# Gathering the rows of a routed tile one tile ahead, and a token list made by one-hot matmuls, in an adaLN block with a top-1 mixture of experts

## What was changed

Two parts. (1) POOL's `body` for tile i gathers the h rows of tile i + 1, as soon as PE has transposed those of tile i, and ahead of the scatter of tile i - 1; the gather of tile 1 stands before the loop, and the separate one behind the loop is gone. (2) The list of token numbers is ordered by tile (two columns of 128 for each tile, 50 in all) and stays on chip. DVE writes for each token its place as a high part (which half tile) and a low part (which row), both as one-hot rows, and PE sums over the 32 chunks the product of the one-hot low part with the one-hot high part times the token's number, which is taken as a multiple of 128 and a rest: 64 matmuls with 50 columns, in four shared steps of 16. The bounds of the tiles are found two steps earlier. The table in DRAM, its fill, the 32 scatters, the read-back and the two transposes are gone.

```diff
         def body(...):                              # POOL, routed stage
-            at = pool.snap(pool.to_reg(e * (T // P) + (i - first) * SUB))
-            pool.wait_ge(s["h_transposed"], i)
+            at, after = pool.snap(pool.to_reg(i * SUB - SUB)), pool.snap(pool.to_reg(i * SUB))
+            pool.wait_ge(s["h_transposed"], i + 1)
             apart_on_pool(nc, g, 9)
-            nc.gpsimd.tensor_copy(index_h[:], g.ids[:, ds(at, SUB)]).then_inc(s["index_h_ready"], 1)
-            pool.wait_ge(s["index_h_ready"], i)
+            nc.gpsimd.tensor_copy(index_h[:], g.ids[:, ds(after, SUB)]).then_inc(s["index_h_ready"], 1)
+            pool.wait_ge(s["index_h_ready"], i + 1)
             apart_on_pool(nc, g, 10)
             gather("h_rows", index_h, rows, "rows_in")
             pool.wait_ge(s["x_ready"], i)
             apart_on_pool(nc, g, 11)
             scatter()
             pool.wait_ge(s["x_rows_out"], SUB * 16 * i)
             apart_on_pool(nc, g, 12)
-            nc.gpsimd.tensor_copy(index_x[:], index_h[:]).then_inc(s["index_x_ready"], 1)
+            nc.gpsimd.tensor_copy(index_x[:], g.ids[:, ds(at, SUB)]).then_inc(s["index_x_ready"], 1)
...
         # POOL, attention and shared stage
-        pool.wait_ge(s["slots_ready"], 1)
-        for c in range(CHUNKS):
-            scatter_tokens(c)
-        pool.wait_ge(s["scattered"], 16 * CHUNKS)
-        pool.sem_inc(s["scattered_all"], 1)
...
+        def find_slots():                           # DVE, end of it
+            order.step(nc.vector.tensor_copy(g.slots[:], top[:]))
+            order.step(nc.vector.tensor_scalar(g.slots[:], g.slots[:], P.bit_length() - 1, None,
+                                               ALU.logical_shift_right))
+            order.step(nc.vector.tensor_copy(g.high[:], g.slots[:]))
+            order.step(nc.vector.scalar_tensor_tensor(g.low[:], g.high[:], -float(P), top[:], ALU.mult, ALU.add))
+        def mark_high():
+            wide = [P, CHUNKS, HALVES]
+            route_order.step(nc.vector.tensor_tensor(g.high_is[:], number[:, 0:HALVES].unsqueeze(1).broadcast_to(wide),
+                                                     g.high[:].unsqueeze(2).broadcast_to(wide), ALU.is_equal))
+        def mark_parts():
+            wide = [P, CHUNKS, HALVES]
+            nc.vector.tensor_tensor(g.chunk_at[:], g.high_is[:], chunk_value.unsqueeze(2).broadcast_to(wide), ALU.mult
+                                    ).then_inc(s["parts_ready"], 1)
+            nc.vector.tensor_scalar(g.part_at[:], g.high_is[:], part_value, None, ALU.mult).then_inc(s["parts_ready"], 1)
+        def mark_low(n):
+            wide = [P, PART, P]
+            cols = slice(n * PART, (n + 1) * PART)
+            nc.vector.tensor_tensor(g.low_is[:, cols], number.unsqueeze(1).broadcast_to(wide),
+                                    g.low[:, cols].unsqueeze(2).broadcast_to(wide), ALU.is_equal
+                                    ).then_inc(s["low_ready"], 1)
...
+        def list_tokens(n):                         # PE
+            pe.wait_ge(s["low_ready"], n + 1)
+            if n == 0:
+                pe.wait_ge(s["parts_ready"], 2)
+            for c in range(n * PART, (n + 1) * PART):
+                nc.tensor.matmul(rows_ps[:, 0:HALVES], g.low_is[:, c], g.chunk_at[:, c], start=(c == 0), stop=False)
+                ins = nc.tensor.matmul(rows_ps[:, 0:HALVES], g.low_is[:, c], g.part_at[:, c], start=False,
+                                       stop=(c == CHUNKS - 1))
+            if c == CHUNKS - 1:
+                ins.then_inc(s["listed"], 1)
```

More of the change, by code:

```diff
@@ L57 @@
 ROUTE_AT = QUADS * (CHUNKS + 3)
-IDS_AFTER = 7
-IDS_AT = FIRST_TILE + IDS_AFTER * KF
-ROUTED = ((0, CHUNKS),)
+LIST_AT = ROUTE_AT + 6
+HALVES = SUB * (TILES_MAX + 1)
+PART = CHUNKS // 4
 TURN = 4
@@ L137, in setup @@
     zeros = g.zeros
-    dummy = g.no_token
     col_ps = g.rows_ps
@@ L160, in sync @@
         sp.wait_ge(zeroed, 1)
-        sp.dma_start(dram["table"].rearrange("(p n) o -> p (n o)", p=P), dummy).then_inc(g.pad_out, 16)
         for name in ("h_rows", "x_mid"):
@@ L184, in pool_later @@
         order(nc.gpsimd.memset(g.ones[:], 1.0))
-        order(nc.gpsimd.memset(g.held_before[:], 0.0))
         for e in range(E):
             order(nc.gpsimd.memset(g.less_eight[:, e:e + 1], float(e - E)))
-            order(nc.gpsimd.memset(g.starts[:, e:e + 1], float(e * T)))
         order(nc.gpsimd.tensor_copy(g.identb[:], g.ident[:]))
@@ L192, in pool_later @@
         order.step(nc.gpsimd.memset(g.pick[:], 1.0))
-        order.step(nc.gpsimd.iota(dummy, pattern=[[1, 2 * P]], base=T, channel_multiplier=0))
         pool.sem_inc(zeroed, 1)
-        order(nc.gpsimd.iota(g.number[:], pattern=[[P, CHUNKS]], base=0, channel_multiplier=1))
+        order(nc.gpsimd.iota(g.counts[:, 0:P], pattern=[[1, P]], base=0, channel_multiplier=0))
+        order(nc.gpsimd.iota(g.counts[:, P:P + CHUNKS], pattern=[[P, CHUNKS]], base=P, channel_multiplier=0))
+        order(nc.gpsimd.iota(g.counts[:, P + CHUNKS:P + CHUNKS + HALVES].rearrange("p (i h) -> p i h", h=SUB),
+                             pattern=[[0, HALVES // SUB], [P, SUB]], base=T + P, channel_multiplier=1))
+        order.step(nc.gpsimd.iota(g.counts[:, P + CHUNKS + HALVES:], pattern=[[0, 1]], base=0, channel_multiplier=1))
+        order(nc.gpsimd.tensor_copy(g.counts_f[:], g.counts[:]))
         for head in range(2):
@@ L549, in attend @@
     h_t = t.sb("h2_t", [P, KD, P])
-    top, chosen_f, held, onehot, in_batch = g.top, g.chosen_f, g.held, g.onehot, g.in_batch
-    whole, tiles, tile_sums, bounds, listed, listed_f = g.whole, g.tiles, g.tile_sums, g.bounds_f, g.listed, g.listed_f
+    top, chosen_f, held, onehot, in_all = g.top, g.chosen_f, g.held, g.onehot, g.in_all
+    whole, tiles, tile_sums, bounds = g.whole, g.tiles, g.tile_sums, g.bounds_f
     s_ps, pt_ps, o_ps, rows_ps = g.s_ps, g.pt_ps, g.o_ps, g.rows_ps
@@ L563, in attend @@
              "hi_split", "lo_split", "h_parts_ready", "gu_done", "gelu_done", "mul_done", "a_hi_done", "a_ready",
-             "y_step", "y_used", "xs_ready", "x_mid_out", "chosen", "ranked", "rank_used", "slots_ready", "scattered",
-             "counted", "tile_h_transposed", "tile_h_hi", "scattered_all", "listed_in", "listed_cast", "list_turned", "bounds_ready")
+             "y_step", "y_used", "xs_ready", "x_mid_out", "chosen", "ranked", "low_ready", "parts_ready",
+             "tile_h_transposed", "tile_h_hi", "listed", "bounds_ready")
     s = {n: t.sem("a_" + n) for n in names}
@@ L643, in sync @@
                 load_weights(sp, g.raw_next, *(dram[n][0] for n in ("W1", "W2", "W3")), g.next_in)
[L644 to L647, removed]
             store_shared(sp, i - 2)
@@ L704, in modulate @@
             assert order.n == 1
[L706 to L712, removed]
+        pool.wait_ge(g.pad_out, 16 * 2)
         for k, c, p in steps():
@@ L926, in bound_gate, with choose @@
             gates_order.step(nc.vector.scalar_tensor_tensor(rows, sign, 1.0, size, ALU.subtract, ALU.mult))
[L928 to L932, removed]
+        def choose():
+            wide = [P, CHUNKS, E]
             experts = g.less_eight[:].unsqueeze(1).broadcast_to(wide)
[L934 to L944, removed]
-                                                     AX.X, ALU.add))
-            nc.vector.tensor_tensor(g.held_before[:, b + 1], g.held_before[:, b], in_batch[:], ALU.add
-                                    ).then_inc(s["chosen"], 1)
@@ L949, in find_slots @@
[L949 to L961, removed]
+            dve.wait_ge(s["logits_used"], CHUNKS)
@@ new lines, in choose @@
+            route_order.step(nc.vector.tensor_reduce(top[:], g.logits[:], AX.X, ALU.max))
+            route_order.step(nc.vector.tensor_tensor(chosen_f[:], g.logits[:],
+                                                     top[:].unsqueeze(2).broadcast_to(wide), ALU.is_ge))
+            route_order.step(nc.vector.tensor_tensor(held[:], chosen_f[:], experts, ALU.mult))
+            route_order.step(nc.vector.tensor_reduce(top[:], held[:], AX.X, ALU.min))
+            route_order.step(nc.vector.tensor_tensor(chosen_f[:], experts,
+                                                     top[:].unsqueeze(2).broadcast_to(wide), ALU.is_equal))
@@ L963, in find_bounds @@
+            nc.vector.tensor_copy(onehot[:], chosen_f[:]).then_inc(s["chosen"], 1)
+            route_order.step(nc.vector.tensor_reduce(in_all[:], chosen_f[:].rearrange("p c e -> p e c"),
+                                                     AX.X, ALU.add))
+            nc.vector.tensor_copy(g.held_all[:], in_all[:]).then_inc(s["chosen"], 1)
         def find_bounds():
             order, E0 = route_order, E // 2
-            dve.wait_ge(s["counted"], 1)
+            dve.wait_ge(s["ranked"], 1)
@@ L980, in find_bounds @@
             order.step(nc.vector.tensor_scalar(bounds[:, 1:], tile_sums[:, at, E0:], 1.0, None, ALU.add))
```

(100 more changed lines are left out.)

## The program it belongs to

```python
x = L0_attn_x                                   # [2, 2048, 256]
h = layernorm(x) * (1 + ca) + sa
x = x + ga * sliding_window_attention(h)        # 16 heads, window 128
h = layernorm(x) * (1 + cb) + sb
x = x + gb * ffn(h)

def ffn(x):                                     # xf = x as [4096, 256]
    shared = geglu(xf, w1s, w2s, w3s)
    idx = jnp.argmax(xf @ Wg, axis=-1)
    for e in range(8):
        y = geglu(xf, W1[e], W2[e], W3[e])      # gelu(x @ w1) * (x @ w2) @ w3
        final = final + jnp.where((idx == e)[:, None], y, 0.0)
    return shared + final
```

## Where the time went without the edit

| | before |
|---|---|
| median of 3 runs | 1326.72 us (1319.83 to 1332.11) |
| the profiled execution's own time | 1321.8 us |
| its span in the profile | 1320.2 us |
| PE, PE weight load busy | 1097.5 us (83%), 1017.6 us (77%) |
| DVE, ACT, POOL busy | 774.4 us (59%), 634.0 us (48%), 570.2 us (43%) |
| shared tiles | until about 787 us, one every 17.5 us |
| routed tiles | from about 787 to about 1308 us, 20 tiles |

### One profiled run, no edit

The page is one execution under the profiler, slowest core; times in us unless marked ns, Lnnn a source line. Parts: engine busy times, 40 slices in busy tenths (PEclk is TensorE's granted clock), DMA queues, the critical chain, the costliest instruction groups (busy, mean ns, idle before and its releaser), DMA issues.

```text
span 1320.2 us, 30316 instructions
## 1 busy us (share of the span) xinstructions
PE 1097.5 (83%) x10845; PEld 1017.6 (77%) x10849; DVE 774.4 (59%) x1821; ACT 634.0 (48%) x1649; POOL 570.2 (43%) x1212
## 2 busy tenths in 40 slices
PE   5998999999999898499999995858595868597985
PEld 5885777777777787499999995858595768597885
DVE  6996998988899744164444443443443623445433
ACT  4665898888888742153333332332332512334321
POOL 5662788878888633500000021442333332443422
PEclk9999999999999899699999997988797978799988
DMA  5998545547444006613111013121303131311110
GB/s 192 313 312 250 139 138 141 141 116 237 129 132 131 14 13 128 14 30 132 33 33 33 25 37 108 45 101 47 119 32 115 36 119 32 119 40 33 41 33 32
DMA packets 131459, 129.24 MB, mean 98 GB/s; under 512 B 10512, under 2 KB 120464, under 8 KB 131344
## 3 DMA queue, kind: packets, MB, share of 16 engines
q1 hardware_dynamic: 118656, 89.43, 24.3%
q0 software_dynamic: 12688, 38.30, 8.7%
HBM read 89.79 MB, written 37.90 MB: 97 GB/s over the span
## 4 chain that ended last, share of the span: by engine, by line
issue 34%; PE 29%; POOL 14%; DVE 9%; DMA 5%; ACT 5%; POOLq 1%; SPq 1%; ACTq 0%; DVEq 0%
PE s_ps L498 4%; PE s_ps L500 4%; PE s_ps L499 4%; DMA out_dram<-x_rows,index_x 4%; POOL rows L1344 3%; POOL scrap L127 2%; POOL x_rows L1344 2%; PE pt_ps L1185 2%; PE s_ps L1075 2%; ACT probs L737 2%; PE pt_ps L1187 2%; PE pt_ps L1186 2%; DVE s_ps L828 2%; DVE neg_max L833 2%; POOL out_dram L1351 2%
## 5 line engine op out<-in xcount | busy, mean ns | idle before, releaser
L498 PE MATMUL s_ps<-s_h_hi,w_lo 128*128 128x256 f32 x1152 | 326.0, 283 | 1.3 <-issue 1.1
L499 PE MATMUL s_ps<-s_h_lo,w_hi 128*128 128x256 f32 x1152 | 324.2, 281 | 0.0
L500 PE MATMUL s_ps<-s_h_hi,w_hi 128*128 128x256 f32 x1152 | 322.9, 280 | 0.0
L127 POOL TENSOR_TENSOR scrap<-scrap 128x1 f32<-128x1 f32 x323 | 73.5, 230 | 571.1 <-DVE x_rows L1476 251.1
L498 PEld LDWEIGHTS s_ps<-s_h_hi,w_lo 128*128 128x128 f32 x1152 | 217.6, 189 | 1.9 <-issue 1.9
L500 PEld LDWEIGHTS s_ps<-s_h_hi,w_hi 128*128 128x128 f32 x1152 | 218.6, 190 | 0.0
L499 PEld LDWEIGHTS s_ps<-s_h_lo,w_hi 128*128 128x128 f32 x1152 | 218.3, 189 | 0.1
L1417 ACT ACTIVATE gelu<-s_ps 128x256 f32<-128x256 f32 x160 | 61.3, 383 | 224.1 <-PE s_ps L500 222.9
L737 ACT ACTIVATE probs<-s_ps,neg_max 128x128 f32<-128x128 f32 x512 | 149.4, 400 | 7.9 <-DVE neg_max L833 7.8
L900 DVE TENSOR_TENSOR a<-gelu,s_ps 128x256 f32<-128x256 f32 x128 | 53.9, 421 | 164.3 <-ACT gelu L790 152.6
L790 ACT ACTIVATE gelu<-s_ps 128x256 f32<-128x256 f32 x128 | 49.3, 385 | 207.7 <-PE s_ps L500 180.7
(11 more groups left out here) (232 smaller groups left out, 3454.2 us busy)
## 6 DMA issues: line engine op xcount, KB each, us to landing
w_raw_next<-in_W POOLq DMA_DIRECT2D x21, 1024.0 KB, 7.2
qk_scratch<-qk_hilo SPq DMA_DIRECT2D x16, 1024.0 KB, 4.7
q_stack<-qk_scratch SPq DMA_DIRECT2D x128, 128.0 KB, 2.9
k_stack<-qk_scratch SPq DMA_DIRECT2D x128, 128.0 KB, 3.0
v_scratch<-v_rows SPq DMA_DIRECT2D x16, 400.0 KB, 2.8
v_win<-v_scratch SPq DMA_DIRECT2D x32, 200.0 KB, 3.4
x_res<-in_x SPq DMA_DIRECT2D x16, 256.0 KB, 2.9
h_rows_scratch<-h SPq DMA_DIRECT2D x32, 128.0 KB, 2.9
```

Source lines behind the costliest of these rows:

```text
L127: return nc.gpsimd.tensor_tensor(g.scrap[:, cell:cell + 1], g.scrap[:, 1:2], g.scrap[:, 1:2], ALU.add)
L498: nc.tensor.matmul(out, l_lo, r_hi, start=(i == 0), stop=False)
L499: nc.tensor.matmul(out, l_hi, r_lo, start=False, stop=False)
L500: last = nc.tensor.matmul(out, l_hi, r_hi, start=False, stop=(i == n - 1))
```

## Measured

Faster: a run takes 14.4% less time than it did.

| | before | after |
|---|---|---|
| median | 1324.31 us (1319.83 to 1332.11, 4 runs) | 1133.51 us (1131.69 to 1136.48, 4 runs) |
| ratio, 95% interval | | 0.8556 [0.8509, 0.8603] |
| span in the profile | 1320.2 us | 1134.9 us |
| mean granted clock | 0.929 | 0.982 |

The change makes the kernel faster by 191 us, 14.4%.

What follows compares the result with a forecast made beforehand. With PE's wait for gathered rows gone, the prediction took routed tiles to run near PE's own 17.5 us pace, at 18 us. It summed 1327 - 161 + 8 = 1174 us and took 1172 us, range 1156 to 1205.

Steps and rivals of the forecast that it cites:

- PE's wait for the gathered h rows: Routed stage: PE sits idle 138.1 us before its row transposes; gathering one tile ahead removes this wait.
- the slow clock behind long waits: Routed stage: PE runs matmuls behind a long wait at the low clock; granted clock 0.87, against 1.00 in shared tiles.
- The stretch with 0.52: Routed stage, after the gate/up part of an expert's first tile: clock 0.52, cited as showing matmuls slowed behind a wait.
- The smaller term that was mis-sized: Routed stage: 18 us for a tile, 360 us for twenty, 161 us less than 521.
- the wait behind the weights: Expert's first tile: gather behind weights lands about 28 us in, PE wants it at about 29; little or nothing left.
- The step that failed: Shared stage: the list costs 8 us, about 5 on PE and perhaps 3 through DVE; scatters leave POOL, off the path.
- the tile's term: Routed stage: 18 us for each of twenty tiles, 161 us less than 521.
- 1327 - 161 + 8 us: Whole kernel: 1327 us before, minus 161 in the routed stage, plus 8 for the list, makes 1174 us.

## Looking back

### Why the prediction was on the right side and yet too high

**What was right.** The prediction held that PE's wait for the gathered h rows goes when POOL issues the gather one tile ahead, and this is the main cause of the gain. PE waited in every routed tile for h rows that POOL had queued too late, behind the scatter of the tile before and, in six tiles, behind a 3 MB weight load. (In these six the gather also stood behind POOL's wait for DVE's splitting of weights, 28.4 us in all, which the prediction didn't name.) The idle time ahead of the row transposes was 138.1 us before and none after, and the routed stage went from 26 to 17.5 us a tile. With the new token list but the old order of the gathers the kernel took 1307.6 us and the idle time stayed at 137.4 us; with the new order it took 1133.5 us. So the order alone is worth 174 of the 191 us. With the gather behind the scatter but ahead of the weight load it took 1252.2 us: both obstacles were real, the scatter chain with about 117 us and the weights with about 54, when they are taken away in that order.

**The clock.** The prediction counted the slow clock behind long waits as a part of the loss, and that holds. Of the 171 us of the routed stage 139 are idle time (521.0 - 381.8 us), and the other 32 are the same matmuls done faster: 20 tiles of 17.5 us keep PE busy 350 us, against 381.8 before. The granted clock of the stage went from 0.87 to 1.00. The stretch with 0.52 that the prediction named is a 16 us wait itself (PE busy 1.2 of 13.5 us); the matmuls behind it are in the next two (stretch, its length; PE, PEld, DVE, ACT, POOL busy; granted clock; DMA share; GB/s):

```profile
1070.00:1073.00 3.00, 3.00 (x16) 3.00 (x16) 1.77 (x6) 0.55 (x1) 0.00 (x0) 0.50 0.00 0
1073.00:1079.00 6.00, 6.00 (x49) 6.00 (x49) 1.32 (x2) 0.01 (x1) 0.00 (x0) 0.92 0.00 0
```

The clock stands at 0.50, the lower level of 1.2 GHz, in the first part of the down products. The page "TensorE: Matmul & The Clock Gate" of the Trainium skill says in Part 1 that an idle array falls to half rate and that activity releases it; the traces agree (0.50 behind the wait, 0.92 in the stretch after it, 1.00 in the shared stage, where PE is always busy).

**The smaller term that was mis-sized.** The prediction took 18 us for a tile, half a microsecond over PE's own pace: it had DVE busy 10.1 of 12 us with the splitting of weights, and held that little or nothing of the wait behind the weights is left. The tiles take 17.5 us, PE's own pace, the first ones of an expert too: 10 us less in twenty tiles. Scatters and weights do still collide (one scatter issued shortly behind a weight load kept POOL waiting 4.4 us for its landing, where others kept it 1.5), but with rows gathered a tile ahead that costs PE nothing: it is busy 334.8 of 335.0 us.

**The step that failed.** The prediction said that the new token list costs 8 us, and that taking away the 32 scatters to the table in DRAM gives nothing back, since POOL wasn't on the path. The list part is a gain of 15 us (1307.6 against 1322.8 us with it alone). The new list is cheaper than was taken: its 64 matmuls start 25 ns apart, about 0.4 us for each step of 16 and so under 2 us in all, where 5 were taken; PE waits for DVE no longer in the shared stage than before (6.9 against 7.1 us). And the scatters weren't free. While they ran PE stood still for 16.4 us, and ACT and DVE with it. With this term alone right the sum would have been 1151 us, below the range; with the tile's term alone right it would have been 1164 us, inside it. So this is the step that failed. It could be read off the page of the kernel before: a dip of PE to 4 tenths in the middle of a shared stage that is otherwise at 9, with the clock at 6 tenths and a wait named "issue". The forecast looked at who waits for POOL (nobody) and not at what POOL's transfers do to the rest.

**What about the scatters did it.** Not their number, nor that they come in a burst: put back as extra work, one behind the other, to the places of the new list, they cost no time (1131.8 us), and neither do they when spread over 200 us (1131.4). Put back to the places of the old table, eight regions 16,384 bytes apart with one for each expert, they cost 38 us (1171.5 us); with the regions 15,808 bytes apart the same scatters cost 6 us (1139.5; the 32 us between these two kernels are the firmest number, since they ran together and differ in one constant). So in these kernels it was small writes to regions 16,384 bytes apart. They held up other traffic: while they ran, a packet of the hardware DMA queue took 0.70 us on average in the kernel before, and 0.05 us in the kernel after.

**What is open.** How this stops the engines isn't shown. In the kernel before ACT started again first, DVE waited for ACT, and PE for DVE; ACT had waited for PE's signal that the gate/up products were done, and this signal came at 546.8 us, though the last matmul before it is recorded at 531.4. What held it the trace doesn't tell, nor which part of the memory the distance of 16,384 bytes overloads. In the kernel with the scatters put back to the old places PE's own matmuls came one by one, with gaps of 0.6 to 0.9 us. A late instruction fetch looks like the culprit, and for the stop of the kernel before it isn't: the one slow fetch there (12 us) starts at 550.6 us, behind the stop, and PE was busy 11.54 of the 12 us that it took. The page "Runtime: NRT & Kernel Launch" of the Trainium skill says under Instruction fetch mechanics that each sequencer fetches its code in 16 KiB blocks through a DMA queue of its own, at a cost that is mostly hidden. The fetch packets of 0.02 MB agree with the block size, and in the kernel before even the fetch of 12 us was hidden. In the kernel with the scatters put back to the old places a fetch falls within the stop; whether it was hidden there was not isolated.

The sum, then: predicted 1327 - 161 + 8 us. Measured in the spans of the two profiled executions, -171 for the routed stage, -18 for the shared one, and 3.6 us lost ahead of it, which stay unexplained.

### What to carry to other kernels

When an engine issues gathers, scatters and bulk loads from one program, put the transfer whose result is wanted soonest at the front, ahead of every wait that it doesn't need: here that reordering alone was worth 13% of the kernel. A wait on PE costs more than its length; count the slow clock behind it (here 32 us on top of 139). And work on an idle engine isn't always free if it moves data: look at what the others do while it runs. If many small writes go to regions a round distance apart, try another distance; here 576 bytes less than 16,384 were worth 32 us, and no third distance was run.

### What the runs showed of the hardware that was not expected

- 32 scatters of 128 four-byte writes, in regions 16,384 bytes apart, made the kernel 38 us slower; with regions 15,808 bytes apart 6 us; by tile, close together, nothing (1171.5, 1139.5 and 1131.8 us). A packet of the hardware DMA queue took 0.47, 0.15 and 0.13 us beside them.
- Such a stop shows as idle time of PE, ACT and DVE together, which ends for the first of them in "remote", a release that the profile doesn't name, and with busy DMA engines (69%) that move little (19 GB/s). The order in which the engines start again (546.8, 547.2 and 548.1 us) tells who waited for whom where the profile says "issue".
- A bf16 matmul of 50 columns behind another starts 25 ns after it, though one is shown as 183 ns long:

```profile
528.79 0.18 PE L1225 MATMUL rows_ps<-chunk_at,low_is 128*128 128x50 bf16 x1
528.82 0.18 PE L1226 MATMUL rows_ps<-part_at,low_is 128*128 128x50 bf16 x1
528.84 0.18 PE L1225 MATMUL rows_ps<-chunk_at,low_is 128*128 128x50 bf16 x1
```
